# A decoder layer on eight cores: ScalarE writes the weights' magnitudes and the softmax bias, with new instruction lists

## The chip, the cores and the metric

One Trainium2 chip, eight NeuronCores, each with one sequence of the batch and all the weights. The metric is the device time of the slowest core in microseconds, over several runs of the same program.

## The reference, cut

For each of 8 sequences x is 256 tokens by 256, in f32. Three blocks, each adding to x:

```python
# attention: 16 heads of 64, inputs = layernorm(x)
scores = triu(K @ Q.T / 8); scores = where(scores == 0, float_min, scores)
attn = softmax(scores, -1)
delta = mean over heads of (diagonal(attn) * (inputs @ WV_down)) @ WV_up
x = x + inputs + delta
# cross: the matrix of each token is picked among 8 by its clipped layer number
x = x + einsum("bsd,sod->bso", layernorm(x), ctx[layer_number])
# feed-forward, NVFP4: blocks of 16 values share an e4m3 scale
def fake_quant(w, global_scale):
    amax = max(abs(block of 16))
    sc8 = e4m3(clip(amax / 6 * global_scale, 0, 448)); dq = sc8 / global_scale
    return fp4_round(block / dq) * dq
x = x + quant_linear(silu(quant_linear(h, gate)) * quant_linear(h, up), down)
```

The global scale of a weight is 448 * 6 / max(abs(w)), so all of a weight's block maxima must be known before any of its values is quantised.

## The kernel before, in words

Each engine has a list of steps written out by hand (the calls at the end of each block function), and semaphores tie the lists together. A step that waits holds up everything behind it in its list. Tokens come in two halves of 128; half 1 is called FIRST and goes ahead.

**SP** issues the loads and then the transposing DMAs of the quantised weights (transpose_weights, L297).

**VectorE** normalises x (L863), then takes the maxima of gate and up (weight_amax, L899, one reduction over 2048 columns by blocks of 16 that lie 64 bytes apart, and a small one, L901). PE spreads a weight's maximum over the partitions (spread_maxima, L674), VectorE reads it (weight_max, L906), makes the block scales (weight_scales), and goes chunk by chunk through the six half weights: quotients (weight_quotients, L966, into w_y, which has two buffers), and, after rounding, the clip and the scale (weight_finish, L955 and L958). Between them stand softmax(half, m): two subtractions of the masked scores (L880), two row minima (L886) and the bias for the exponential (L889). Then come the diagonal, the attention weights, the value scaling, the sums with two more layer norms (add_attention L1010, add_cross L1017), the quantisation of x (x_scales, quantise_x) and of the hidden values (hidden_scales, hidden_quotients, hidden_round), and the last addition (add_ffn, L1059).

**ScalarE** copies results out of PSUM (project L469, copy_scores L477, copy_value L489), takes the exponentials (L483), widens the attention weights (L499), and does the two passes of rounding that it has (weight_magic, L505 and L506).

**GpSimd** multiplies keys by queries for the diagonal (product, L381), makes clipped layer numbers (find_layers, L358 to L361) and eight masks (mask_layers, L365), adds and subtracts in the rounding of the weights (weight_round, L388 and L390, half a chunk a step), and masks the tokens for the cross block (tokens_of_layer, L371, 8 per half). It also has the inverse deviation (rstd, L339) and scale_input (L345).

**PE** projects keys and queries (L606, eight pairs, two PSUM buffers, so that project(k) waits for ScalarE's copy of k - 2), computes scores (L643, L646), diagonals (L653), values, the spreads, the cross block (L714), gate and up (L735), the transposition of the hidden values (transpose_hidden, L749) and down (L761).

Waits that matter around the change: weight_quotients(w) from w = 2 waits until both halves of round w - 2 are done, since they share a buffer:

```python
if w >= 2:
    dve.wait_ge(w_rounded, 2 * w - 2)
```

copy_diagonal waits for all eight diagonals, scale_input(h) feeds x_scales(h), and PE's down(h, j) waits for ScalarE's copy of transpose_hidden(h, j).

## Time and profile before

| | us |
|---|---|
| median of 3 runs | 124.32 (124.29 to 124.51) |
| the profiled execution | 124.52 |
| its span on the slowest core (core 7) | 122.7 |
| spans of the eight cores | 119.8 to 122.7 |
| VectorE busy | 97.9 |
| PE busy | 81.1 |
| GpSimd busy | 67.6 |
| ScalarE busy | 54.2 |

The span goes from a core's first to its last instruction; the time of the execution has 1.8 us more. Busy time says how much an engine did, not whether anybody waited for it; for that one reads the idle pieces in a timeline and who ended them. In the views DVE is VectorE, ACT is ScalarE, POOL is GpSimd and L899 is line 899 of the kernel. An f32 matmul shows as two records.

### The profile page before, as it was taken

How to read it: one execution, taken by the hardware profiler on the slowest of the kernel's cores; microseconds unless marked ns; L12 is line 12 of the kernel's file. 1: busy time of each engine (PE TensorE's matmuls, PEld its weight loads, DVE VectorE, ACT ScalarE, POOL GpSimd, SP SyncE). 2: the span in 40 equal slices, each digit the busy share in tenths (PEclk: the TensorE clock that was granted, in tenths of full speed). 3: DMA queues.
4: the chain of work that ended last, by engine and by line, in shares of the span. 5: the costliest groups of instructions: out<-in, count | busy, mean ns of one | idle time of the engine just before them, and what ended most of it. 6: DMA issues, size and time to landing. Idle time of an engine off the chain costs nothing.

```text
span 122.7 us, 1341 instructions; the slowest of 8 cores (119.8 to 122.7 us)
## 1 busy us (share of the span) xinstructions
PE 81.1 (66%) x400; PEld 60.3 (49%) x400; DVE 97.9 (80%) x197; ACT 54.2 (44%) x127; POOL 67.6 (55%) x83
## 2 busy tenths in 40 slices
PE   4867219999997891599566797998666075010571
PEld 4855218868786580467344666786542021010340
DVE  0516988999999959599999993926978999999961
ACT  4013000369789895639798640100017376031330
POOL 5302000999999999990049999999912008600000
PEclk9999955899999999657999999999999955555577
DMA  3999899800000999900000040000590000004002
GB/s 85 217 286 288 315 350 329 297 19 0 0 3 3 155 347 296 296 24 0 0 0 0 0 86 0 0 0 0 115 146 0 0 0 0 3 0 86 0 7 78
DMA packets 8503, 11.75 MB, mean 96 GB/s; under 512 B 6576, under 2 KB 6960, under 8 KB 7600
## 3 DMA queue, kind: packets, MB, share of 16 engines
q1 hardware_dynamic: 8496, 11.67, 34.7%
q8 instruction: 3, 0.05, 0.2%
q14 instruction: 4, 0.03, 0.2%
HBM read 9.83 MB, written 0.26 MB: 82 GB/s over the span
## 4 chain that ended last, share of the span: by engine, by line
POOL 43%; DVE 16%; DMA 13%; PE 9%; issue 9%; ACT 3%; SPq 3%; POOLq 0%; DVEq 0%
DMA layers_in<-layers 13%; POOL T L371 10%; POOL w_y L388 8%; POOL ffn_raw L390 7%; POOL kq_prod L381 6%; POOL layer_mask L365 6%; PE bank L606 4%; DVE bank L1039 2%; PE bank L761 2%; DVE h_s L1040 2%; DVE bank L951 2%; DVE kq L977 2%; DVE bank L976 1%; PE bank L643 1%; POOL ln_rstd L339 1%
## 5 line engine op out<-in xcount | busy, mean ns | idle before, releaser
L388 POOL TENSOR_TENSOR w_y<-w_y,w_m 128x512 f32<-128x512 f32 x12 | 14.3, 1192 | 15.4 <-ACT w_m L506 15.3
L606 PE MATMUL bank<-xnT,wkq_raw 128*128 128x256 f32 x64 | 16.8, 419 | 0.7 <-ACT xnT L465 0.7
L714 PE MATMUL bank<-ctx_sb,T 128*128 128x256 f32 x64 | 14.6, 381 | 1.5 <-POOL T L371 1.4
L390 POOL TENSOR_TENSOR ffn_raw<-w_y,w_m 128x512 bf16<-128x512 f32 x12 | 14.8, 1232 | 0.9
L483 ACT ACTIVATE T<-T,row_bias 128x128 f32<-128x128 f32 (+1 forms) x32 | 14.2, 446 | 2.5 <-DVE row_bias L889 2.5
L606 PEld LDWEIGHTS bank<-xnT,wkq_raw 128*128 128x128 f32 x64 | 13.3, 214 | 2.9 <-ACT xnT L465 0.9
L899 DVE TENSOR_REDUCE w_s<-ffn_raw 128x128 f32<-128x2048 f32 x3 | 10.9, 3639 | 3.6 <-DMA ffn_raw<-gate_w 3.6
L714 PEld LDWEIGHTS bank<-ctx_sb,T 128*128 128x128 f32 x64 | 11.9, 190 | 3.7 <-issue 2.2
L371 POOL TENSOR_TENSOR T<-xn2T,layer_mask 128x256 f32<-128x256 f32 x16 | 12.0, 783 | 0.0
L469 ACT ACTIVATE kq<-bank 128x512 f32<-128x512 f32 x8 | 4.7, 591 | 15.6 <-PE bank L606 15.6
L381 POOL TENSOR_TENSOR kq_prod<-kq 128x256 f32<-128x256 f32 x8 | 8.6, 1079 | 4.7 <-ACT kq L469 4.5
L698 PE MATMUL bank<-wo_sb,vT 128*128 128x256 f32 x32 | 7.9, 390 | 3.0 <-DVE vT L1005 3.0
L749 PE MATMUL bank<-ident_b,kq 128*128 128x128 bf16 x16 | 2.2, 286 | 11.1 <-DVE kq L958 11.1
L606 PE MATMUL bank<-xnT,wv_raw 128*128 128x256 f32 x32 | 9.5, 450 | 0.0
L966 DVE TENSOR_TENSOR w_y<-ffn_raw,w_s 128x1024 f32<-128x1024 f32 x6 | 9.2, 1541 | 0.1
L643 PE MATMUL bank<-kq 64*128 64x128 f32 (+1 forms) x64 | 7.6, 369 | 1.6 <-ACT kq L469 1.5
L698 PEld LDWEIGHTS bank<-wo_sb,vT 128*128 128x128 f32 x32 | 5.7, 189 | 4.8 <-DVE vT L1005 2.9
L365 POOL TENSOR_SCALAR layer_mask<-layer_no 128x256 bf16<-128x256 f32 x8 | 7.6, 959 | 0.3
L749 PEld LDWEIGHTS bank<-ident_b,kq 128*128 128x128 bf16 x16 | 1.3, 122 | 13.1 <-DVE kq L958 13.1
L880 DVE SCALAR_TENSOR_TENSOR T<-T,bank 128x512 f32<-128x512 f32 x12 | 7.6, 678 | 0.0
L886 DVE TENSOR_REDUCE row_min<-T 128x2 f32<-128x512 f32 (+1 forms) x12 | 7.6, 674 | 0.0
L606 PEld LDWEIGHTS bank<-xnT,wv_raw 128*128 128x128 f32 x32 | 6.9, 227 | 1.0
(128 smaller groups left out, 172.9 us busy)
## 6 DMA issues: line engine op xcount, KB each, us to landing
wkq_raw<-wkq SPq DMA_DIRECT2D x4, 512.0 KB, 13.5
ctx_sb<-ctx_t SPq DMA_DIRECT2D x2, 1024.0 KB, 9.6
ffn_raw<-gate_w SPq DMA_DIRECT2D x1, 1024.0 KB, 8.5
ffn_raw<-up_w SPq DMA_DIRECT2D x1, 1024.0 KB, 11.8
wv_raw<-wv_down SPq DMA_DIRECT2D x1, 1024.0 KB, 16.0
ffn_raw<-down_w SPq DMA_DIRECT2D x1, 1024.0 KB, 18.8
wo_sb<-wv_up SPq DMA_DIRECT2D x1, 1024.0 KB, 9.5
x_all<-x SPq DMA_DIRECT2D x1, 257.0 KB, 3.0
```

What stands on the lines that cost most here:

```text
L365: nc.gpsimd.tensor_scalar(layer_mask[:, i], layer_no[:, 0], float(i), None, ALU.is_equal).then_inc(masks_ready, 1)
L371: nc.gpsimd.tensor_tensor(xm[h][:, l], xn2T[:, h], layer_mask[:, l, half_rows(h)].unsqueeze(1).to_broadcast([P, EC, P]), ALU.mult).then_in ...
L381: nc.gpsimd.tensor_tensor(kq_prod[:, k], kq[:, k, 0], kq[:, k, 1], ALU.mult).then_inc(prod_ready, 1)
L388: nc.gpsimd.tensor_tensor(w_y[:, w % 2, piece(g)], w_y[:, w % 2, piece(g)], w_m[:, w % 2, piece(g)], ALU.add).then_inc(w_sum, 1)
L390: nc.gpsimd.tensor_tensor(wq4(n, f)[:, piece(g)], w_y[:, w % 2, piece(g)], w_m[:, w % 2, piece(g)], ALU.subtract).then_inc(w_rounded, 1)
L483: e = nc.scalar.activation(T(half, u)[:, i], T(half, u)[:, i], ACT.Exp, bias=row_bias[:, half, h:h + 1], scale=-EXP_SCALE, accum_out=row_s ...
L606: m = nc.tensor.matmul(dst, w[:, c], xnT[:, c], start=(c == 0), stop=(c == EC - 1))
L643: nc.tensor.matmul(banks[j][:, i * width:(i + 1) * width], kq[rows, k, 0, half_rows(half)], kq[rows, k, 1, first:S], start=(i == 0), stop= ...
L698: m = nc.tensor.matmul(delta_ps[h], vT[:, p, half_rows(h)], wo_sb[:, p], start=(p == 0), stop=(p == PAIRS - 1))
L714: m = nc.tensor.matmul(y_ps[h], xm[h][:, l, c], ctx_sb[:, l, c], start=(l == 0 and c == 0), stop=(l == L - 1 and c == EC - 1))
L899: step(nc.vector.tensor_reduce(w_s[:, n, 0].rearrange("p (a n) -> p a n", n=nb), by_block(ffn_raw[:, n], nb).rearrange("p a k n -> p a n k ...
L966: nc.vector.tensor_tensor(by_block(w_y[:, w % 2], nb), by_block(ffn_raw[:, n, chunk(f)], nb), spread(w_s[:, n, INV, chunk_blocks(f)], nb), ...
```

## The change

**ScalarE writes magnitudes.** A new tile w_abs (128 x 2048, f32), and weight_abs(n, f) on ScalarE: the absolute values of one half weight, 1024 columns, written so that the 16 values of a block lie side by side. VectorE's weight_amax(n) now waits for each half and reduces it on its own, 64 blocks of 16 neighbouring values; then the small reduction as before. A half of w_abs is written again for the next weight once VectorE has taken it.

**ScalarE makes the bias.** The multiplication of L889 is taken off VectorE's list; ScalarE does it in bias(half, m), a step of its own that waits for the minima.

**New lists.** All five lists are written in another order. The words that came with the change say that the layer numbers load ahead of up; in SP's list they come behind it. The loads: down comes ahead of the third key-query group, then the layer numbers, the first ctx half, the last key-query group, wv and wo. Bytes ahead of the layer numbers are as many as before: down (1 MB) is there in place of wv (1 MB).

```diff
+        w_abs = sb("w_abs", [P, 2 * CHUNK])
@@ SP
             load_gate_up(1)
             load_wkq(1)
+            load_down()
             load_wkq(2)
+            load_layers()
+            load_ctx(0)
+            load_wkq(3)
             load_wv()
-            load_layers()
-            load_down()
-            load_wkq(3)
+            load_wo()
             transpose_weights(0)
             load_ctx(1)
...
@@ ScalarE
+            def bias(half, m):
+                at = SCORES.index((half, m))
+                act.wait_ge(min_ready, 2 * at + 2)
+                n = (4, 8)[half]
+                nc.scalar.mul(row_bias[:, half, n * m:n * m + n], row_min[:, half, n * m:n * m + n], EXP_SCALE).then_inc(bias_ready, 1)
...
+            def weight_abs(n, f):
+                act.wait_ge(w_in[n], 16)
+                if n:
+                    act.wait_ge(w_abs_taken[n - 1], f + 1)
+                nb = blocks(n)
+                out = w_abs[:, chunk(f)].rearrange("p (a n k) -> p a k n", n=nb, k=BLOCK)
+                nc.scalar.activation(out, by_block(ffn_raw[:, n, chunk(f)], nb), ACT.Abs).then_inc(w_abs_ready[n], 1)
...
             copy_tokens()
+            weight_abs(0, 0)
+            weight_abs(0, 1)
             project(0)
+            weight_abs(1, 0)
+            weight_abs(1, 1)
             project(1)
             project(2)
+            weight_abs(2, 0)
+            weight_abs(2, 1)
             project(3)
             project(4)
...
@@ VectorE
-                dve.wait_ge(min_ready, 2 * at + 2)
-                n = (4, 8)[half]
-                nc.vector.tensor_scalar(row_bias[:, half, n * m:n * m + n], row_min[:, half, n * m:n * m + n], EXP_SCALE, None, ALU.mult).then_inc(bias_ready, 1)
...
             def weight_amax(n):
-                dve.wait_ge(w_in[n], 16)
                 nb = blocks(n)
-                step(nc.vector.tensor_reduce(w_s[:, n, 0].rearrange("p (a n) -> p a n", n=nb), by_block(ffn_raw[:, n], nb).rearrange("p a k n -> p a n k"),
-                                             AX.X, ALU.max, apply_absolute_value=True))
+                for f in range(2):
+                    dve.wait_ge(w_abs_ready[n], f + 1)
+                    last = nc.vector.tensor_reduce(w_s[:, n, 0, chunk_blocks(f)], w_abs[:, chunk(f)].rearrange("p (b k) -> p b k", k=BLOCK), AX.X, ALU.max)
+                    last.then_inc(w_abs_taken[n], 1)
+                dve.wait_ge(w_abs_taken[n], 2)
                 nc.vector.tensor_reduce(wmax[:, 0, n:n + 1], w_s[:, n, 0], AX.X, ALU.max).then_inc(amax_done, 1)
```

VectorE's list from the first softmax to the attention sum now reads (new order): softmax(1,0), softmax(0,0), weight_amax(2), weight_quotients(2), softmax(0,1), weight_finish(0), softmax(1,1), weight_quotients(3), softmax(0,2), copy_diagonal, weight_finish(1), shift_diagonal(1), weight_max(2,1), attention_weights(1), weight_scales(2,1), scale_values(1,0), softmax(0,3), scale_values(1,1), output_scales, shift_diagonal(0), weight_finish(2), attention_weights(0), add_attention(1). Quotients 4 and 5 come behind it. ScalarE's weight_magic(3), before behind the last score copy but for the exponentials, now follows diagonal_exp(1). In the hidden stage VectorE has hidden_product(0,0) ahead of hidden_quotients(1,1), and hidden_quotients(0,0) and hidden_round(0,0) ahead of hidden_quotients(0,1) and hidden_round(1,1).

Three places show how instructions move. First PE's list behind the first two projections; wkq_raw rows are projections, wmax rows the spreads of gate's and up's maxima, the pair_sel row is diagonal(0). Before:

```order
L606 MATMUL bank<-xnT,wkq_raw 128x256 x8
L674 MATMUL bank<-ident,wmax 128x128
L653 MATMUL bank<-pair_sel,kq_prod 128x2 x2
L674 MATMUL bank<-ident,wmax 128x128
L606 MATMUL bank<-xnT,wkq_raw 128x256 x12
```

With the change:

```order
L636 MATMUL bank<-xnT,wkq_raw 128x256 x8
L704 MATMUL bank<-ident,wmax 128x128
L636 MATMUL bank<-xnT,wkq_raw 128x256 x4
L704 MATMUL bank<-ident,wmax 128x128
L636 MATMUL bank<-xnT,wkq_raw 128x256 x8
```

project(2), the row of four, has moved ahead of up's spread, and diagonal(0) is gone from here.

Second, GpSimd's list from the last layer-number operation on; kq_prod are products, layer_mask masks, xs the residual, and the pairs of w_y and ffn_raw the halves of rounds 0 and 1. Before:

```order
L361 TENSOR_SCALAR layer_no<-layer_no 128x256
L381 TENSOR_TENSOR kq_prod<-kq 128x256 x2
L365 TENSOR_SCALAR layer_mask<-layer_no 128x256 x2
L381 TENSOR_TENSOR kq_prod<-kq 128x256
L376 TENSOR_TENSOR xs<-x_all,xn 128x512
L388 TENSOR_TENSOR w_y<-w_y,w_m 128x512
L390 TENSOR_TENSOR ffn_raw<-w_y,w_m 128x512
L388 TENSOR_TENSOR w_y<-w_y,w_m 128x512
L390 TENSOR_TENSOR ffn_raw<-w_y,w_m 128x512
L381 TENSOR_TENSOR kq_prod<-kq 128x256 x2
L388 TENSOR_TENSOR w_y<-w_y,w_m 128x512
L390 TENSOR_TENSOR ffn_raw<-w_y,w_m 128x512
```

With the change:

```order
L364 TENSOR_SCALAR layer_no<-layer_no 128x256
L368 TENSOR_SCALAR layer_mask<-layer_no 128x256 x4
L384 TENSOR_TENSOR kq_prod<-kq 128x256
L379 TENSOR_TENSOR xs<-x_all,xn 128x512
L384 TENSOR_TENSOR kq_prod<-kq 128x256 x2
L391 TENSOR_TENSOR w_y<-w_y,w_m 128x512
L393 TENSOR_TENSOR ffn_raw<-w_y,w_m 128x512
L391 TENSOR_TENSOR w_y<-w_y,w_m 128x512
L393 TENSOR_TENSOR ffn_raw<-w_y,w_m 128x512
L368 TENSOR_SCALAR layer_mask<-layer_no 128x256 x2
L384 TENSOR_TENSOR kq_prod<-kq 128x256
L391 TENSOR_TENSOR w_y<-w_y,w_m 128x512
```

Four masks now stand ahead of the first round and two more, later another two, ahead of the halves of round 1; one product, the seventh, has moved behind it.

Third, the end of PE's list; kq rows with ident_b are transposes of hidden values, four a step, and downT rows are down, four a step. Before:

```order
L735 MATMUL bank<-upT,xqT 128x512 x2
L749 MATMUL bank<-ident_b,kq 128x128 x8
L761 MATMUL bank<-downT,kq 128x256 x4
L749 MATMUL bank<-ident_b,kq 128x128 x4
L761 MATMUL bank<-downT,kq 128x256 x8
L749 MATMUL bank<-ident_b,kq 128x128 x4
L761 MATMUL bank<-downT,kq 128x256 x4
```

With the change:

```order
L765 MATMUL bank<-upT,xqT 128x512 x2
L779 MATMUL bank<-ident_b,kq 128x128 x12
L791 MATMUL bank<-downT,kq 128x256 x8
L779 MATMUL bank<-ident_b,kq 128x128 x4
L791 MATMUL bank<-downT,kq 128x256 x8
```

Before, one down(1, j) stood between the transposes and two ahead of the last; now three transposes come first, and down(0,0) stands with down(0,1) behind the last transposition.

## Rows read from the trace of the kernel before

**Rows 1.** The page: busy time by engine, granted clock by slice, chain by engine
```profile
PE 81.1 (66%) x400; PEld 60.3 (49%) x400; DVE 97.9 (80%) x197; ACT 54.2 (44%) x127; POOL 67.6 (55%) x83
...
PEclk9999955899999999657999999999999955555577
...
POOL 43%; DVE 16%; DMA 13%; PE 9%; issue 9%; ACT 3%; SPq 3%; POOLq 0%; DVEq 0%
```

**Rows 2.** Timeline of VectorE: start us, us, engine line operation [idle before]
```profile
10.13 3.60 DVE L899 TENSOR_REDUCE w_s<-ffn_raw 128x128 f32<-128x2048 f32 x1 [3.60 <-DMA ffn_raw<-gate_w]
...
13.97 3.56 DVE L899 TENSOR_REDUCE w_s<-ffn_raw 128x128 f32<-128x2048 f32 x1
...
18.74 0.42 DVE L906 TENSOR_REDUCE wmax<-bank 128x2 f32<-128x256 f32 x1 [0.89 <-PE bank L674]
...
27.52 3.75 DVE L899 TENSOR_REDUCE w_s<-ffn_raw 128x128 f32<-128x2048 f32 x1
...
32.70 1.27 DVE L886 TENSOR_REDUCE row_min<-T 128x4 f32<-128x512 f32 x2
...
38.58 2.17 DVE L966 TENSOR_TENSOR w_y<-ffn_raw,w_s 128x1024 f32<-128x1024 f32 x1
...
44.84 0.61 DVE L955 TENSOR_SCALAR ffn_raw<-ffn_raw 128x1024 bf16<-128x1024 bf16 x1 [1.24 <-POOL ffn_raw L390]
...
48.68 1.22 DVE L966 TENSOR_TENSOR w_y<-ffn_raw,w_s 128x1024 f32<-128x1024 f32 x1
...
51.58 0.19 DVE L981 COPY dg<-bank 128x32 f32<-128x32 f32 x1 [1.49 <-PE bank L653]
...
67.11 0.42 DVE L1010 SCALAR_TENSOR_TENSOR res<-bank,xs 128x256 f32<-128x256 f32 x1
...
117.85 0.42 DVE L958 TENSOR_TENSOR kq<-kq,h_s 128x512 bf16<-128x512 bf16 x1
...
120.05 0.48 DVE L1059 SCALAR_TENSOR_TENSOR res<-bank,sc,res 128x256 f32<-128x256 f32 x1 [1.38 <-PE bank L761]
```

**Rows 3.** Timeline of GpSimd, 21 to 89 us
```profile
21.20 0.67 POOL L358 CAST layer_no<-layers_in 128x256 f32<-128x256 int32 x1 [9.84 <-DMA layers_in<-layers]
...
25.15 3.04 POOL L381 TENSOR_TENSOR kq_prod<-kq 128x256 f32<-128x256 f32 x2
28.16 1.68 POOL L365 TENSOR_SCALAR layer_mask<-layer_no 128x256 bf16<-128x256 f32 x2
...
43.65 1.16 POOL L390 TENSOR_TENSOR ffn_raw<-w_y,w_m 128x512 bf16<-128x512 f32 x1
...
62.85 1.16 POOL L388 TENSOR_TENSOR w_y<-w_y,w_m 128x512 f32<-128x512 f32 x1 [7.68 <-ACT w_m L506]
...
65.32 2.20 POOL L365 TENSOR_SCALAR layer_mask<-layer_no 128x256 bf16<-128x256 f32 x2
...
70.68 3.72 POOL L371 TENSOR_TENSOR T<-xn2T,layer_mask 128x256 f32<-128x256 f32 x4
...
86.18 2.55 POOL L371 TENSOR_TENSOR T<-xn2T,layer_mask 128x256 f32<-128x256 f32 x4
```

**Rows 4.** Groups by line and form: count | busy us, mean ns | idle before
```profile
L899 DVE TENSOR_REDUCE w_s<-ffn_raw 128x128 f32<-128x2048 f32 x3 | 10.9, 3639 | 3.6 <-DMA ffn_raw<-gate_w 3.6
...
L505 ACT ACTIVATE w_m<-w_y 128x1024 bf16<-128x1024 f32 x6 | 6.4, 1062 | 0.5 <-DVE w_y L966 0.5
...
L889 DVE TENSOR_SCALAR row_bias<-row_min 128x4 f32<-128x4 f32 x4 | 1.5, 378 | 0.1
```

**Rows 5.** DMA issues of 2.5 to 3.0 us: KB, us to landing
```profile
wkq_raw<-wkq SPq DMA_DIRECT2D x1, 512.0 KB, 13.1
```

**Rows 6.** Timeline of PE: projections, and the last stage
```profile
51.41 3.76 PE L606 MATMUL bank<-xnT,wv_raw 128*128 128x256 f32 x8
...
114.50 1.06 PE L761 MATMUL bank<-downT,kq 128*128 128x256 bf16 x4
...
119.41 0.61 PE L761 MATMUL bank<-downT,kq 128*128 128x256 bf16 x4 [0.68 <-ACT kq L532]
```

More of the change, by code:

```diff
@@ L193, in decoder_layer @@
         act_step = sem("act_step")
+        w_abs_ready = [sem(f"w_abs_ready{n}") for n in range(3)]
+        w_abs_taken = [sem(f"w_abs_taken{n}") for n in range(3)]
         wT_in = [sem(f"wT_in{w}") for w in range(6)]
@@ L434, in _ @@
             tokens_of_layer(1, 6)
+            weight_round(4, 0)
             tokens_of_layer(1, 7)
+            rstd(1, 0)
             tokens_of_layer(0, 0)
@@ L446, in _ @@
             tokens_of_layer(0, 7)
-            rstd(1, 0)
             rstd(2, 0)
@@ L571, in _ @@
             widen_attention(1, 1)
+            copy_scores(0, 6)
+            bias(0, 2)
             copy_scores(0, 7)
-            weight_magic(3)
+            exp(0, 3)
             exp(0, 4)
             exp(0, 5)
+            bias(0, 3)
             exp(0, 6)
@@ L773, in _ @@
             spread_maxima(0)
-            diagonal(0)
+            project(2)
             spread_maxima(1)
-            project(2)
             project(3)
@@ L781, in _ @@
             project(5)
-            diagonal(1)
+            diagonal(0)
             project(6)
             scores(0, 1)
-            project(7)
+            diagonal(1)
             diagonal(2)
             diagonal(3)
+            project(7)
             value(0)
+            scores(1, 1)
+            spread_maxima(2)
+            value(1)
+            scores(0, 2)
             diagonal(4)
-            scores(1, 1)
-            scores(0, 2)
-            value(1)
+            value(2)
             diagonal(5)
             diagonal(6)
-            spread_maxima(2)
             diagonal(7)
-            value(2)
+            value(3)
             scores(0, 3)
-            value(3)
             spread_attention(1, 0)
@@ L832, in _ @@
             transpose_hidden(1, 0)
+            transpose_hidden(0, 0)
             transpose_hidden(1, 1)
             down(1, 0)
-            transpose_hidden(0, 0)
             down(1, 1)
+            transpose_hidden(0, 1)
             down(0, 0)
-            transpose_hidden(0, 1)
             down(0, 1)
```

98 lines of the change are left out of this document (49 added, 49 removed).

## The prediction

> **What bounds the kernel now.** The page comes first. VectorE is busiest, 97.9 us of a span of 122.7, yet the chain that ended last runs through GpSimd for 43% and has 13% of DMA, which is the landing of the layer numbers at its start [rows 1, 3]. So two engines hand the bound to each other, and a saving on one counts only until it meets the other. The timelines show where. VectorE idles until gate_w lands, then takes its maxima: 3.60 us for gate and the same for up, begun 0.2 us after the small maximum of gate [rows 2]. GpSimd can't begin its four layer-number operations before 21.20, and from 25.15 it is busy without a gap until 55; the second half of weight round 1 ends at 44.8 [rows 3]. VectorE idles 1.24 us for that round and 1.49 us for the last diagonal, which waited for a product of GpSimd [rows 2]. GpSimd then idles 7.68 us for ScalarE's w_m of chunk 3 [rows 3].
>
> **The magnitudes.** The three reductions of L899 take 3639 ns each [rows 4]. The new ones read 1024 columns side by side. The nearest rows are the 512-column reductions of the score minima, 1.27 us for two [rows 2]: 0.6 us each when pipelined, hence 1.2 us for 1024 columns, 2.4 us for a weight; at the old rate of 1.78 ns per column it would be 3.64. I take 2.4, since the inner stride is now 1. On ScalarE come six passes of 128x1024. The nearest row is L505, 1062 ns [rows 4]; the upper bound is what VectorE paid per column for the same 64-byte hops, 1.8 us. I take 1.06.
> The Trainium skill (SBUF — State Buffer, Door 1: The DMA port swizzle) speaks against this edit: each access that crosses to a new 16-byte line pays a penalty, and the new writes go 64 bytes apart. By it the passes would be near the 1.8 us bound; by the row they are 1.06 us. The sum below is the same by both.
> For gate: 10.13, two passes, the second reduction, 0.3 for the small maximum: 13.8 in place of 14.06. For up, landing just before 13.97: 13.97 + 2.1 + 1.2 + 0.3 = 17.6 in place of 17.9. **But PE's list now has project(2) ahead of up's spread.** Its weights land at 2.57 + 13.1 = 15.7 [rows 5]; the granted clock stands at 0.5 (the 1.2 GHz level) in the sixth and seventh slice, 15.3 to 21.5, after PE had been nearly idle from 11.6 [rows 1]. A projection is eight records, and eight such, begun at 51.41 in a slice at 0.5, took 3.76 us [rows 1, 6]. So project(2) runs to 19.4, and VectorE gets the spread maxima near 20.1, not 18.74: 1.3 us later. If the clock were full, project(2) would take half of that and end near 17.6, and nothing be lost. Even passes of 1.8 us (up ready at 19.1) would hide behind project(2).
> From there VectorE has its scales and two quotients (18.74 to 27.52, 8.8 us [rows 2]), so 28.9; two softmax steps of 2.45 and the down maxima, 2.7 instead of 3.8 + 0.3: it is ready for quotient 2 near 36.4, where before that quotient began at 38.58.
>
> **GpSimd's list.** Quotient 2 must wait for round 0 and quotient 3 for round 1, as they reuse w_y. Before, from 25.15 to the end of round 1 there were six products, two masks, the residual and two rounds: 19.6 us. Now there are five products and eight masks. A product is 0.7 us free of conflict, a mask 0.82 (1.68 for two) [rows 3]. So -0.7 + 6 x 0.86 = +4.5. Something comes off: two products beside VectorE's quotients 0 and 1 took 3.04 us, 0.8 more for each quotient; two masks beside quotient 4 took 2.20, only 0.5 more for one [rows 3]. Masks now stand beside three quotients, so I give back 3 x 0.3, say 1.0. Round 1 ends at 44.8 + 3.5 = 48.3. VectorE, done with softmax(1,1) by about 45.3, idles 3 us, and quotient 3 starts at 48.3, before at 48.68 [rows 2]. **The early savings of VectorE (1.4 of down's maxima, five biases, the idle 1.24) are spent in that wait.** Bounds: no conflicts at all gives 45.9; masks at 1.1, as beside quotient 4, and nothing given back gives 50.7.
> What the Trainium skill says (GPSIMD Engine Reference, 1. Specifications) is that GpSimd shares its SBUF interfaces with VectorE and contends with VectorE instructions that have two SBUF inputs. By that rule taken whole, masks beside quotients wait as long as products do.
>
> **From quotient 3 to the first half's attention sum.** Before, 48.68 to 67.11, 18.4 us [rows 2]. Out of this stretch go the wait of 1.49 for the diagonal, quotient 4 (1.4) and three biases (about 0.5; each 378 ns for the small form [rows 4]); into it come finish 1 (1.3), finish 2 (1.1) and the output scales (1.3). Sum +0.3, which with the 0.4 gained gives the same 67.1. ScalarE's biases cost it 0.2 us each and lie in its gaps there; without that cover each would delay an exponential by as much.
>
> **Tokens.** Before, round 3 ran to 69.96 and held rstd and the first token product, at 70.68 [rows 3], though the tokens had been transposed and copied by 69.8. Round 3 now ends long before: 0.8 us earlier. But rstd(1,0) and one more token product, 0.64 as in 2.55 for four [rows 3], together 1.2, now stand ahead of scale_input(1): +0.4, and with one token product fewer beside VectorE's small x scales, -0.7. Sum -0.3. The cross of half 1 ends earlier too, since three of its layers, not four, wait behind the second transposition, but VectorE then waits for round 4.
>
> **The tail.** VectorE has the same work from 91 us to its last round and hides the swaps. Behind it, before, PE did the last transposition at once, ScalarE copied (0.6), PE finished with four records in 0.61, and the last addition came at 120.05, 1.8 us after the end of the last round, 117.85 + 0.42 [rows 2, 6]. Now down(1,0) and down(1,1) start only after transpose_hidden(1,1), which needs the round before last, and down(0,0) stands behind the last transposition. At the 1.2 GHz level four records of down take 1.06 us [rows 6]; the granted clock was 0.5 up to 116.6 and 0.7 on the mean of the last two slices, after PE had worked with one short pause from 114.1 [rows 1]. PE's work before the end is thinner now, so I take 1.2 GHz: transposition 0.6, two downs 2.1, against 2.1 of VectorE's round: PE is 0.7 late, then 0.5, then down(0,0) 1.06 where the copy took 0.6, then 1.06 or 0.6. Together 2.8 to 3.2 us for 1.8: **+1.0**. If the clock rises as before: 0.
>
> **Sum:** 0 - 0.3 + 1.0 = +0.7. The profiled execution took 124.52 us (span 122.7 and 1.8 around it), 0.2 above the median of 124.32; on the median: **125.0 us**. The own range of this case is 124.4 to 125.8. A measurement of this kernel can tell about 0.2% (0.25 us) from no change.
>
> **Rivals.** *GpSimd doesn't hold VectorE up* (0.30). The masks cost 0.82 and meet no conflict, round 1 ends at 45.9, and VectorE keeps its lead: -2.4 instead of -0.4, so -2.0 more, and with the tail +0.7 - 2.0: 123.0 (122.4 to 123.8). For it: VectorE loses 5 us of work; against it: free of conflict the list of before would take 16.5 us from 25.15 (six products, two masks, the residual at 1.24, eight rounding operations at 1.16 with their gaps of 0.07), and it took 19.6; the two products alone show 1.6 of the 3.1. *The tail costs nothing* (0.13): the clock is back at 2.4 GHz, and only the -0.3 stays: 124.0, half of it inside 0.2%. *Masks stall whole behind quotients* (0.12), ending slower still: each mask that meets a quotient waits it out, so 1.0 isn't given back, and the masks of 4 and 5 beside quotient 2 lose 0.7 more: +1.7 on the forecast, 126.7. It decides as soon as round 1 ends after 49 us. This is the contention that the cited rule of the Trainium skill would give. *The change doesn't do what its words say*: they put the layer numbers ahead of up, which would let GpSimd begin some 7 us earlier; the list has them behind up, two key-query groups and down, as many bytes as before, so their landing stays at 21.1. That is read off the list, and has no chance of its own.
>
> **How the numbers follow.** Forecast 0.45, GpSimd free 0.30, free tail 0.13, masks stalled 0.12. Faster: 0.30 + 0.06 = 0.36. Same: 0.07 + 0.05 for the low edge of the forecast = 0.12. Slower: 0.52. Range 122.6 to 126.8: it takes in the rivals below and above up to their prices; 2 in 10 stay out.
>
> **What would show it.** Right: a new idle of about 3 us on VectorE ahead of quotient 3, released by GpSimd; round 1 ending near 48.3; the spread maxima read after 19.5; the second reductions near 1.2 us; over 2.5 us between VectorE's last round and its last addition. Wrong: quotient 3 starting before 47 us or after 49.5; a granted clock near 1 in the last 4 us; layer numbers landing before 20.

## The result and the profile after

The changed kernel takes 129.13 us in the median of four runs (128.44 to 129.57), beside 124.41 (124.29 to 125.87) for the kernel before: a ratio of 1.035, 95% interval 1.026 to 1.044. It is slower, as forecast, but by 4.7 us and not by 0.7, and outside the range. The profiled execution took 128.44 us (span 126.7, core 6), 3.92 more than the profiled one of before. Some executions of a kernel run some per cent longer, with the cores of one die slower at a lower granted clock: all ratios leave them out, and of kernel 1 below, whose profiled execution was such a one, the table shows only the cores 0 to 3 of the other die.

The timeline of VectorE in the changed kernel (start, duration, line, operation, and in brackets the idle time ahead and what released it) holds the account:

```profile
12.40 1.22 DVE L927 TENSOR_REDUCE w_s<-w_abs 128x64 f32<-128x1024 f32 x1 [5.39 <-ACT w_abs L517]
...
20.27 0.43 DVE L935 TENSOR_REDUCE wmax<-bank 128x2 f32<-128x256 f32 x1 [0.58 <-PE bank L704]
...
37.42 1.23 DVE L995 TENSOR_TENSOR w_y<-ffn_raw,w_s 128x1024 f32<-128x1024 f32 x1 [0.60 <-POOL ffn_raw L393]
...
48.99 1.73 DVE L995 TENSOR_TENSOR w_y<-ffn_raw,w_s 128x1024 f32<-128x1024 f32 x1 [3.68 <-POOL ffn_raw L393]
...
53.12 0.81 DVE L984 TENSOR_SCALAR ffn_raw<-ffn_raw 128x1024 bf16<-128x1024 bf16 x1
53.97 1.52 DVE L987 TENSOR_TENSOR ffn_raw<-ffn_raw,w_s 128x1024 bf16<-128x1024 bf16 x1
...
59.19 0.29 DVE L975 SCALAR_TENSOR_TENSOR w_s<-w_s 128x128 f32<-128x128 f32 x1
59.40 1.25 DVE L976 TENSOR_TENSOR w_s<-w_s 128x128 bf16<-128x128 f32 x1
60.68 0.95 DVE L977 RECIPROCAL w_s<-w_s 128x128 f32<-128x128 f32 x1
61.67 1.26 DVE L947 TENSOR_SCALAR w_s<-w_s,sc 128x128 f32<-128x128 f32 x1
...
70.33 0.42 DVE L1039 SCALAR_TENSOR_TENSOR res<-bank,xs 128x256 f32<-128x256 f32 x1 [0.88 <-PE bank L728]
...
121.11 0.42 DVE L987 TENSOR_TENSOR kq<-kq,h_s 128x512 bf16<-128x512 bf16 x1
...
123.97 0.48 DVE L1088 SCALAR_TENSOR_TENSOR res<-bank,sc,res 128x256 f32<-128x256 f32 x1 [1.66 <-PE bank L791]
```

Against [rows 2]: quotient 3 starts at 48.99 (before 48.68), the sum of half 1 at 70.33 (67.11), the last addition at 123.97 (120.05). So 0.3 us are lost up to quotient 3 (VectorE's fourth weight_quotients, counted from 0), **2.9 between quotient 3 and the sum**, nothing in the next stretch up to the x quotient (22.06 us in both), nothing from there to the last round (29.1 in both), and 0.7 in the tail (2.44 for 1.78). That makes 3.9.

GpSimd's timeline shows what stands behind the first two:

```profile
20.76 0.40 POOL L361 CAST layer_no<-layers_in 128x256 f32<-128x256 int32 x1 [5.41 <-DMA layers_in<-layers]
...
24.56 4.29 POOL L368 TENSOR_SCALAR layer_mask<-layer_no 128x256 bf16<-128x256 f32 x4
...
37.47 2.81 POOL L368 TENSOR_SCALAR layer_mask<-layer_no 128x256 bf16<-128x256 f32 x2
...
44.03 1.77 POOL L368 TENSOR_SCALAR layer_mask<-layer_no 128x256 bf16<-128x256 f32 x2
...
47.80 1.15 POOL L393 TENSOR_TENSOR ffn_raw<-w_y,w_m 128x512 bf16<-128x512 f32 x1
...
59.20 1.30 POOL L391 TENSOR_TENSOR w_y<-w_y,w_m 128x512 f32<-128x512 f32 x1 [2.69 <-ACT w_m L524]
60.58 1.16 POOL L393 TENSOR_TENSOR ffn_raw<-w_y,w_m 128x512 bf16<-128x512 f32 x1
61.69 1.16 POOL L391 TENSOR_TENSOR w_y<-w_y,w_m 128x512 f32<-128x512 f32 x1
62.92 1.16 POOL L393 TENSOR_TENSOR ffn_raw<-w_y,w_m 128x512 bf16<-128x512 f32 x1
```

All eight masks stand ahead of round 1, which ends at 48.95, and quotient 3 starts then. Round 3 runs from 59.20 to 64.08. Before, it began at 62.85, when VectorE was already at work on the scores [rows 3]. Now two of the small scale operations of down lie beside it, and each takes 1.25 us for 0.29.

PE's timeline shows the end of the stretch, and also that the third projection, which stands between the two spreads, was short:

```profile
16.06 1.89 PE L636 MATMUL bank<-xnT,wkq_raw 128*128 128x256 f32 x8
...
63.80 6.49 PE L728 MATMUL bank<-wo_sb,vT 128*128 128x256 f32 x16 [1.60 <-DVE vT L1034]
```

From the page, the granted clock in 40 slices (3.17 us each) and the two groups of the new operation:

```profile
PEclk9976999999999997568555999999997555555559
...
L927 DVE TENSOR_REDUCE w_s<-w_abs 128x64 f32<-128x1024 f32 x6 | 7.2, 1214 | 7.2 <-ACT w_abs L517 7.2
...
L517 ACT ACTIVATE w_abs<-ffn_raw 128x1024 f32<-128x1024 f32 x6 | 11.1, 1948 | 2.3 <-DMA ffn_raw<-gate_w 2.3
```

The projection between the spreads ran at the full level of 2.4 GHz, and from the twenty-first to the twenty-third slice, 63 to 73 us, the clock stands at 0.5, the 1.2 GHz level, where before it was full from 58 us on [rows 1]. ScalarE's passes take 1.95 us, somewhat above the bound of 1.8 and not at the 1.06 of the forecast; VectorE's reductions take 1.21, as forecast.

### The profile page after: what moved, and what is told of

Same layout as the page of the kernel before. It is cut to its first block, busy times and chain, and to the rows that moved or that the text cites. A ratio compares the mean times of both kernels' runs of the same rounds, so it can differ in the third digit from the quotient of the medians.

```text
span 126.7 us, 1352 instructions; the slowest of 8 cores (124.6 to 126.7 us)
## 1 busy us (share of the span) xinstructions
PE 84.9 (67%) x400; PEld 62.4 (49%) x400; DVE 95.1 (75%) x194; ACT 65.3 (52%) x139; POOL 67.5 (53%) x83
## 4 chain that ended last, share of the span: by engine, by line
POOL 38%; DVE 22%; issue 17%; DMA 13%; PE 4%; SPq 3%; ACT 2%; POOLq 0%; DVEq 0%
DMA layers_in<-layers 13%; POOL T L374 7%; POOL w_y L391 7%; POOL layer_mask L368 7%; POOL ffn_raw L393 6%; POOL kq_prod L384 3%; PE bank L791 3%; POOL ln_rstd L342 3%; DVE bank L1068 2%; DVE ffn_raw L987 2%; DVE bank L980 2%; DVE h_s L1069 2%; DVE kq L1006 2%; SPq L273 2%; DVE bank L1005 1%
## 5 line engine op out<-in xcount | busy, mean ns | idle before, releaser
L391 POOL TENSOR_TENSOR w_y<-w_y,w_m 128x512 f32<-128x512 f32 x12 | 14.5, 1206 | 10.3 <-ACT w_m L524 10.3
L393 POOL TENSOR_TENSOR ffn_raw<-w_y,w_m 128x512 bf16<-128x512 f32 x12 | 14.6, 1217 | 0.9
L927 DVE TENSOR_REDUCE w_s<-w_abs 128x64 f32<-128x1024 f32 x6 | 7.2, 1214 | 7.2 <-ACT w_abs L517 7.2
L342 POOL TENSOR_TENSOR ln_rstd<-ln_var,minus_half 128x1 f32<-128x1 f32 x6 | 4.4, 736 | 15.0 <-DVE ln_var L899 12.0
L517 ACT ACTIVATE w_abs<-ffn_raw 128x1024 f32<-128x1024 f32 x6 | 11.1, 1948 | 2.3 <-DMA ffn_raw<-gate_w 2.3
L995 DVE TENSOR_TENSOR w_y<-ffn_raw,w_s 128x1024 f32<-128x1024 f32 x6 | 8.4, 1418 | 4.3 <-POOL ffn_raw L393 4.3
L384 POOL TENSOR_TENSOR kq_prod<-kq 128x256 f32<-128x256 f32 x8 | 7.2, 917 | 8.2 <-ACT kq L472 8.1
L728 PE MATMUL bank<-wo_sb,vT 128*128 128x256 f32 x32 | 10.2, 488 | 1.6 <-DVE vT L1034 1.6
L728 PEld LDWEIGHTS bank<-wo_sb,vT 128*128 128x128 f32 x32 | 7.9, 253 | 3.7 <-issue 2.0
L368 POOL TENSOR_SCALAR layer_mask<-layer_no 128x256 bf16<-128x256 f32 x8 | 8.7, 1102 | 0.4
L673 PE MATMUL bank<-kq 64*128 64x128 f32 (+1 forms) x64 | 6.9, 343 | 2.3 <-ACT kq L472 2.2
L528 ACT ACTIVATE x_m<-x_all 128x256 bf16<-128x256 f32 x2 | 0.8, 417 | 14.2 <-DVE x_all L980 14.2
L910 DVE SCALAR_TENSOR_TENSOR T<-T,bank 128x512 f32<-128x512 f32 x12 | 7.6, 676 | 0.0
```

What stands on the lines that cost most here:

```text
L342: nc.gpsimd.tensor_tensor(ln_rstd[:, i, h:h + 1], ln_var[:, i, h:h + 1], minus_half[:, 0:1], ALU.pow).then_inc(ln_ready[i][h], 1)
L368: nc.gpsimd.tensor_scalar(layer_mask[:, i], layer_no[:, 0], float(i), None, ALU.is_equal).then_inc(masks_ready, 1)
L384: nc.gpsimd.tensor_tensor(kq_prod[:, k], kq[:, k, 0], kq[:, k, 1], ALU.mult).then_inc(prod_ready, 1)
L391: nc.gpsimd.tensor_tensor(w_y[:, w % 2, piece(g)], w_y[:, w % 2, piece(g)], w_m[:, w % 2, piece(g)], ALU.add).then_inc(w_sum, 1)
L393: nc.gpsimd.tensor_tensor(wq4(n, f)[:, piece(g)], w_y[:, w % 2, piece(g)], w_m[:, w % 2, piece(g)], ALU.subtract).then_inc(w_rounded, 1)
L517: nc.scalar.activation(out, by_block(ffn_raw[:, n, chunk(f)], nb), ACT.Abs).then_inc(w_abs_ready[n], 1)
```

## The experiments

Each kernel is the changed one, or kernel 4 or 13 of the table, with one or more steps put back or moved; all compute the whole layer. The table gives the ratio to the kernel before, and for the eight cores of the profiled execution the lowest and highest of: the start of quotient 3, the stretch from there to the sum of half 1, the next one up to the x quotient, and the tail from VectorE's last round to its last addition (us). Between x quotient and last round lie 29.1 us in all rows, on three cores of kernel 13 29.6. One more, 12, has its result in the text.

| kernel | ratio (95%) | quotient 3 | to the sum | to x | tail |
|---|---|---|---|---|---|
| before | 1 | 46.8-48.7 | 16.8-18.5 | 21.7-22.3 | 1.8-2.4 |
| changed | 1.035 (1.026-1.044) | 48.4-49.0 | 20.4-21.3 | 22.0-22.3 | 2.0-2.5 |
| 2 maxima on VectorE | 1.034 (1.030-1.037) | 48.7-49.4 | 20.4-21.5 | 22.0-22.3 | 2.1-2.4 |
| 3 tail lists of before | 1.038 (1.035-1.041) | 48.5-50.3 | 20.4-21.6 | 22.0-22.3 | 2.0-2.5 |
| 5 lists alone | 1.025 (1.019-1.032) | 47.3-49.2 | 20.7-21.6 | 22.0-22.3 | 2.0-2.5 |
| 8 magnitudes in place | 1.028 (1.022-1.035) | 47.4-49.3 | 20.4-21.6 | 22.0-22.3 | 2.1-2.4 |
| 4 operations alone | 0.995 (0.989-1.000) | 48.2-50.1 | 16.4-16.8 | 21.8-22.2 | 1.8-2.4 |
| 16 the same again | 0.996 (0.991-1.002) | 48.1-49.9 | 16.4-17.6 | 21.8-22.2 | 1.8-2.4 |
| 1 masks late (cores 0 to 3) | 1.012 (1.006-1.017) | 45.7-46.3 | 20.7-21.5 | 22.0-22.3 | 2.0-2.3 |
| 7 layer numbers first | 1.019 (1.012-1.026) | 46.8-48.1 | 20.6-21.6 | 22.0-22.3 | 2.1-2.5 |
| 6 round 3 late | 1.022 (1.014-1.031) | 48.3-49.4 | 19.7-19.8 | 22.0-22.4 | 2.0-2.5 |
| 13 both late (1 and 6) | 1.002 (0.998-1.006) | 45.4-47.0 | 19.5-20.9 | 22.0-22.9 | 2.0-2.5 |
| 14 and VectorE's middle | 1.039 (1.031-1.046) | 48.2-50.0 | 19.1-20.6 | 22.5-25.8 | 2.1-2.5 |
| 9 three steps behind | 1.080 (1.075-1.084) | 48.3-49.8 | 21.1-22.2 | 26.2-27.7 | 2.1-2.5 |
| 10 scales behind too | 1.043 (1.039-1.047) | 48.2-49.0 | 16.3-16.4 | 27.3-28.2 | 2.4-2.5 |
| 11 before's lists, w_m of 3 early | 1.026 (1.022-1.030) | 48.4-49.2 | 20.4-22.5 | 21.4 | 1.8-2.4 |
| 15 4 and layers first | 0.990 (0.982-0.998) | 49.2-50.7 | 16.4-16.8 | 21.8-22.2 | 1.8-2.4 |

### Is it the operations or the lists?

**4 and 16: both operations on ScalarE, with the lists of before.** ScalarE gets the passes two at a time behind copy_tokens, project(0) and project(3), and each bias ahead of the exponential that needs it.

> Both new operations on ScalarE, but all five lists as before (magnitude passes behind copy_tokens, project(0) and project(3), each bias ahead of the first exponential that needs it). If the lists make the loss: near the kernel before, 123.5 to 125. If the operations make it (ScalarE's passes of 1944 ns delay the projections' copies and with them GpSimd's products): 127 or more.

> The lists of before with both operations on ScalarE, again, in more rounds: alone it gave 0.9945 [0.9893, 0.9996]. If the operations gain by themselves, 0.990 to 0.997 with an interval that leaves out 1; if that was the spread of the runs, 0.998 to 1.002.

Measured 0.995 and 0.996: no loss. A gain isn't shown: the first interval ends just below 1, the second, from more executions, takes 1 in. **5: the new lists with the operations of before** (maxima and bias on VectorE).

> The kernel before (maxima from the raw weights and biases on VectorE) with the five new lists. The lists of before with the new operations gave 0.5% less than the kernel before, and the masks account for some 2% of the 3.5%. Theory M+L (the lists make the whole loss, the operations gain a little): 129.5 to 130.5, with the same wait at quotient 3. Rival (the operations are bad only within these lists): 127 or less.

Measured 1.025, with the long stretch to the sum: between the two forecasts, and its interval overlaps that of the changed kernel. The wait at quotient 3 isn't the same, as was expected, but 1.24 us on all eight cores for 3.68 on most: without the two operations on ScalarE VectorE comes later and waits less. So most of the loss lies in the lists; whether some 1% comes from having the operations within these lists isn't told apart from the spread. **2: the maxima on VectorE again, the rest as changed.**

> The changed kernel with the old maxima: VectorE reduces 2048 columns from the raw weights, no passes of magnitudes on ScalarE; biases on ScalarE and new lists stay. Theory A (six passes of 1944 ns cost the early part): the spread maxima are read near 19, 1.3 us earlier, and the time falls by 1 us or more, 128. Theory M: that lead and the 1.4 us that the down maxima cost more on VectorE both vanish in the wait at quotient 3: 129.1 within 0.4.

Measured 1.034 for 1.035. The maxima are a matter of indifference: their spread is read at 18.8 to 19.8 us, for 19.7 to 20.5, and VectorE gives the lead back in the wait for GpSimd at quotient 3, 3.68 us in both kernels. **8: magnitudes left where they are read**, so that ScalarE writes side by side and VectorE's half reductions read in steps of 64 bytes:

```diff
-                out = w_abs[:, chunk(f)].rearrange("p (a n k) -> p a k n", n=nb, k=BLOCK)
+                out = by_block(w_abs[:, chunk(f)], nb)
```

> The changed kernel with ScalarE's magnitudes written in the order in which they are read, and VectorE's reductions over blocks 64 bytes apart again, on half weights. Prices: a pass falls from 1944 ns to about 1.06 us, a reduction rises from 1.22 to 1.82. For a weight that is 1.8 us less on ScalarE and 1.2 more on VectorE: the spread maxima come 0.5 to 1 us earlier. Theory M: hidden in the wait at quotient 3, the time stays within 0.4 of 129.1. Theory A: 1 us less.

Its groups by tile (minimum, median and maximum in ns):

```profile
L517 ACT ACTIVATE w_abs<-ffn_raw x6: 1040/1057/1057, 10.0 to 20.7; 128x1024 f32<-128x1024 f32 x6
L927 DVE TENSOR_REDUCE w_s<-w_abs x6: 1859/1882/1925, 11.1 to 34.5; 128x64 f32<-128x1024 f32 x6
```

The same pass takes 1057 ns when its writes are side by side, 1948 when they go 64 bytes apart; on VectorE the same change costs 1882 for 1214. The hop is paid once, on whichever engine has it, and the time (1.028) is not told apart from the changed kernel's.

### What holds quotient 3: the masks

**1: GpSimd's list of before up to rstd(1, 1)**; two masks ahead of round 0, four behind round 1, two in round 3. The products move back with them.

> The changed kernel with GpSimd's list of before up to rstd(1,1): two masks ahead of round 0, four behind round 1, two before the last half of round 3. Theory M (the masks ahead of round 1 hold VectorE): round 1 of the weights ends near 44, quotient 3 starts near 45 and not at 49, and most of it reaches the end: 3 to 4 us less than the changed kernel, 125 to 126. Theory L (the place of finish 1, output scales and finish 2 in VectorE's list, with the contention there, makes the loss): the wait at quotient 3 goes but the sum of half 1 comes less than 1 us earlier: 128 to 129. Theory A (the slow ScalarE passes): no change, 129.

```diff
-            mask_layers(0)
-            mask_layers(2)
             product(1)
-            attention_residual()
             product(2)
+            mask_layers(0)
             product(3)
+            attention_residual()
...
-            mask_layers(4)
-            mask_layers(6)
...
             product(6)
             weight_round(1, 1)
+            mask_layers(2)
+            mask_layers(4)
```

Measured 1.012: 2.3% of the 3.5. Quotient 3 starts 2.2 to 2.9 us earlier on cores 0 to 3, and without a wait. The stretch behind it grows by up to 0.9 us there, as VectorE now comes to the diagonal before PE has it and waits 0.55 to 1.15 us. VectorE's timeline on core 1:

```profile
46.15 1.21 DVE L995 TENSOR_TENSOR w_y<-ffn_raw,w_s 128x1024 f32<-128x1024 f32 x1
...
50.92 0.19 DVE L1010 COPY dg<-bank 128x32 f32<-128x32 f32 x1 [1.15 <-PE bank L683]
```

**7: layer numbers loaded ahead of up**, as the words of the change have it.

> The changed kernel with the load of the layer numbers ahead of up, as the words of the change have it: 128 KB ahead of 1 MB. Theory M: GpSimd makes the masks while it would idle (layer numbers land near 10.5), all eight or at least four before 20; round 1 ends near 44 in place of 49, the wait at quotient 3 goes, the time falls by 3 us or more, below 126. Rival (GpSimd's list puts the masks behind product(1), which waits for kq and for up's landing anyway, and the later conflicts eat the lead): 128.

```diff
+            load_layers()
             load_gate_up(1)
```

Measured 1.019, nearer to the rival than to the 3 us of theory M; quotient 3 waits 1.64 us instead of 3.68. GpSimd has the layer numbers 5 us earlier, yet most of that isn't used, as GpSimd then waits for the first w_m:

```profile
15.46 0.40 POOL L361 CAST layer_no<-layers_in 128x256 f32<-128x256 int32 x1
...
32.40 1.15 POOL L391 TENSOR_TENSOR w_y<-w_y,w_m 128x512 f32<-128x512 f32 x1 [6.20 <-ACT w_m L524]
```

### What lengthens the stretch to the sum

**6: ScalarE's w_m of chunk 3 behind copy_scores(0, 7) again**, so that GpSimd's round 3 comes late.

> The changed kernel with weight_magic(3) where ScalarE had it before, behind copy_scores(0,7), so that GpSimd's round 3 no longer stands beside VectorE's weight_scales(2,1), two of whose operations took 1.25 us for 0.28. Theory C (that conflict and the late widening cost 2 to 3 us between quotient 3 and the sum of half 1): that stretch falls from 21.3 us to 19 and the time to 127. Rival (the conflicts only move to the operations behind, and PE is still slow there): 0.5 us or less.

```diff
             diagonal_exp(1)
-            weight_magic(3)
...
             copy_scores(0, 7)
+            weight_magic(3)
```

Measured 1.022, with an interval that overlaps the changed kernel's, and 19.8 us on all eight cores for 20.4 to 21.3. L976 and L947 are back at 0.28 and 0.29 us there. But the rival is right in part: the late round 3 now meets finish 2, whose clip (L984) takes 1.39 us on all eight cores for 0.42 in the changed kernel, and L957 takes 0.47 or 0.48 for 0.22: 1.2 of the 1.9 us saved are given back. Core 3, VectorE and GpSimd:

```profile
65.68 1.39 DVE L984 TENSOR_SCALAR ffn_raw<-ffn_raw 128x1024 bf16<-128x1024 bf16 x1
```

```profile
65.60 1.19 POOL L393 TENSOR_TENSOR ffn_raw<-w_y,w_m 128x512 bf16<-128x512 f32 x1
```

What is gained besides is the wait for PE at the sum, which cores 4 and 6 of the changed kernel had (0.87 and 0.88 us). **13: 1 and 6 together.**

> The changed kernel with two of its lists mended at once: GpSimd's masks where they stood before, and ScalarE's w_m of chunk 3 behind copy_scores(0, 7) again. Alone they gave 2.3% (ratio 1.0116) and 1.3% (1.0221) of 3.5%. If they are two separate causes, they add up: ratio 0.995 to 1.003, with quotient 3 starting at 45.4 to 47.6 us and the stretch from there to the sum of half 1 at 19.8 or below. If they are two ways to spend the same wait (round 3 later only helps where quotient 3 is late), the ratio stays at 1.010 to 1.015.

Measured 1.002: 2.3% and 1.3% add up to 3.3 of the 3.5. **These two moves account for the loss in time.** They don't restore the course of before: the stretch to the sum is still 19.5 to 20.9 us for 16.8 to 18.5, and it is paid for by a quotient 3 that starts 1.4 to 1.7 us earlier than before. On core 1 two rows of VectorE and two of GpSimd show that round 3 does little harm where it begins now:

```profile
59.60 1.28 DVE L910 SCALAR_TENSOR_TENSOR T<-T,bank 128x512 f32<-128x512 f32 x2
60.79 1.27 DVE L916 TENSOR_REDUCE row_min<-T 128x2 f32<-128x512 f32 x2
```

```profile
60.64 1.16 POOL L391 TENSOR_TENSOR w_y<-w_y,w_m 128x512 f32<-128x512 f32 x1 [5.67 <-ACT w_m L524]
61.87 1.16 POOL L393 TENSOR_TENSOR ffn_raw<-w_y,w_m 128x512 bf16<-128x512 f32 x1
```

The subtractions of the scores (L910, with PSUM as one input) and the minima take as long beside the rounding as without it, and finish 2 (L984 at 0.41 us) falls beside masks, not beside the rounding as in kernel 6. **11: the opposite test: kernel 4, which loses nothing, with this one step early.**

> The kernel with the lists of before and both operations on ScalarE (0.5% under the kernel before), with weight_magic(3) moved ahead of diagonal_exp(1), where ScalarE idles 3 us. GpSimd's idle of 5 us goes and rounds no longer hold the tokens (0.7 us); but round 3 then stands beside VectorE's weight_scales(2,1). If the conflict costs as in the changed kernel (1.9 us), nothing is gained: within 0.5 of the run with the lists of before. Without it: 1 us less.

```diff
+            weight_magic(3)
             diagonal_exp(1)
...
             copy_scores(0, 7)
-            weight_magic(3)
```

Measured 1.026, against 0.995 and 0.996: **one step of two ScalarE passes, put into a gap where ScalarE was idle, costs 3%**, 4 to 6 us of the stretch. VectorE's timeline on core 3:

```profile
56.67 0.17 DVE L1025 TENSOR_SCALAR dg_t<-row_min 128x16 f32<-128x16 f32 x1 [2.17 <-ACT T L492]
56.88 1.01 DVE L1026 TENSOR_TENSOR row_sum<-row_sum,dg_t 128x16 f32<-128x16 f32 x1
...
59.83 1.27 DVE L974 TENSOR_TENSOR w_s<-w_s 128x128 f32<-128x128 f32 x1
61.13 1.20 DVE L975 SCALAR_TENSOR_TENSOR w_s<-w_s 128x128 f32<-128x128 f32 x1
...
71.49 0.42 DVE L1039 SCALAR_TENSOR_TENSOR res<-bank,xs 128x256 f32<-128x256 f32 x1 [1.70 <-PE bank L728]
```

Three things come together on this core: the exponentials behind it come late (2.17 us of wait, since L1025 needs their sums), small operations fall beside the rounding (1.01, 1.27 and 1.20 us for 0.17, 0.29 and 0.29), and PE's projections of the values run at the 1.2 GHz level, for which VectorE waits 1.70 us. That is 2.17 + 2.73 + 1.70 = 6.6 us for the 6.1 by which the stretch is longer here than in kernel 4 (22.5 for 16.4), which has a collision of its own (L1025, 1.10 us). The windows of 60 to 70 us show the last (PE's busy time and records first, the granted clock behind the GpSimd column); kernel before, changed kernel, kernel 13 and kernel 11 in turn:

```profile
60.00:70.00 10.00, 6.66 (x36) 4.84 (x35) 9.72 (x21) 8.47 (x25) 6.75 (x7) 1.00 0.00 0
```

```profile
60.00:70.00 10.00, 8.14 (x24) 6.51 (x24) 9.10 (x21) 7.55 (x28) 3.92 (x4) 0.53 0.00 0
```

```profile
60.00:70.00 10.00, 6.50 (x28) 5.23 (x27) 9.17 (x26) 7.18 (x26) 8.17 (x8) 0.84 0.13 26
```

```profile
60.00:70.00 10.00, 6.10 (x21) 4.76 (x19) 9.22 (x16) 5.32 (x22) 2.10 (x2) 0.53 0.00 0
```

What the low clock costs by itself can be read off two cores of kernel 11, which come to the same place at the same time. PE on core 0 and on core 3:

```profile
64.67 5.15 PE L728 MATMUL bank<-wo_sb,vT 128*128 128x256 f32 x16 [3.96 <-DVE vT L1034]
```

```profile
64.71 6.75 PE L728 MATMUL bank<-wo_sb,vT 128*128 128x256 f32 x16 [3.90 <-DVE vT L1034]
```

From 64 to 70 us the granted clock was 0.70 on core 0 and 0.50 on core 3; VectorE waits for nothing at the sum of core 0 and reaches it 20.9 us after quotient 3, on core 3 after 22.5. So the low clock costs 1.6 us there, and the rest of the loss is there without it. In the changed kernel it is the same in small: over 60 to 70 us cores 4 and 6 had 0.53, wait 0.9 us and take 21.3, the six others had 0.60 to 0.67, wait 0.35 us or not at all and take 20.4 to 20.8. Why the clock came back sooner on some cores than on others, no run shows.

### Can VectorE's list mend it?

**9: finish 1, finish 2 and the output scales behind weight_quotients(4)**, out of the stretch.

> The changed kernel with three steps of VectorE's list, weight_finish(1), weight_finish(2) and output_scales, moved behind add_attention(1) and weight_quotients(4). From the sum of half 1 to VectorE's first x quotient the runs so far all took 21.7 to 22.4 us whatever stood there, and from quotient 3 to that sum 16.8 to 18.5 before and 20.4 to 21.3 with the change. Theory L (what the lists put ahead of the sum is paid in full, what they put behind it costs nothing): the stretch ahead of the sum falls by the 2.3 + 1.1 + 1.1 us that these took, less what ScalarE's exponentials and PE then hold (1 to 2 us), the one behind stays: 126 to 127. Theory M2 (the stretch is long because of GpSimd's conflicts, which move to other operations): 128.5 to 129.

```diff
-            weight_finish(1)
...
-            output_scales()
...
-            weight_finish(2)
...
             weight_quotients(4)
+            weight_finish(1)
+            weight_finish(2)
+            output_scales()
             scale_values(0, 1)
```

Measured 1.080. With three steps gone that had taken 4.45 us, the stretch isn't shorter: four operations of down's scale step now fall beside round 3.

```profile
58.10 1.20 DVE L971 TENSOR_SCALAR w_s<-w_s,sc 128x128 f32<-128x128 f32 x1
59.34 1.20 DVE L973 TENSOR_SCALAR w_s<-w_s 128x128 bf16<-128x128 f32 x1
60.58 1.14 DVE L974 TENSOR_TENSOR w_s<-w_s 128x128 f32<-128x128 f32 x1
61.76 1.20 DVE L975 SCALAR_TENSOR_TENSOR w_s<-w_s 128x128 f32<-128x128 f32 x1
...
69.96 0.25 DVE L1027 RECIPROCAL dg_t<-row_sum 128x16 f32<-128x16 f32 x1 [1.50 <-ACT T L492]
```

And the three steps stand ahead of scale_values(0, 1), on which the sum of half 0 hangs: the next stretch grows from 22 to between 26.2 and 27.7 us. That placing was a mistake, and the run says nothing on the steps alone. **10: weight_scales(2, 1) behind the sum too, and scale_values(0, 1) ahead of it.**

> As the last, and weight_scales(2,1) too behind the sum, ahead of weight_quotients(4), with scale_values(0,1) ahead of it. Theory L: 3.4 to 5.3 us more go from the stretch ahead of the sum, until ScalarE's exponentials of softmax(0,3) or PE's value projection (4 us for half 1) end last: 123 to 125. If quotient 4, now later, holds GpSimd's round 4 and the cross block, the stretch behind the sum grows and the time stays above 126.

The stretch falls to 16.3 us on every core, below that of before; but the next one is 27.3 to 28.2, since add_attention(0) stands behind all that was moved, and the whole is 1.043. **12: kernel 11 with scales, quotients 4 and the widening rearranged so that no small operation meets round 3.**

> The last, and in VectorE's list weight_scales(2,1) and weight_quotients(4) behind add_attention(1) and both value scalings of half 0, softmax(0,3) ahead of scale_values(1,0), finish 2, output scales and quotient 5 behind add_attention(0); copy_scores(0,7) next to (0,6); weight_round(4,0) behind all tokens of half 1. Theory L: the sum of half 1 comes 14 us after quotient 3 in place of 16.4, the stretch behind it stays 22: 121.5 to 122.5. If round 4 is then late for the cross block or for finish 4: 123 to 125.

Measured 1.046 (1.041 to 1.051), worse than kernel 11. On cores 4 to 7 the sum does come earlier, 16.0 to 17.7 us after quotient 3, though not the 14 of theory L; the next stretch, expected to stay at 22, is 24.7 us, for 21.4 in kernel 11. **14: kernel 13 with VectorE's list of before from the second quotient to add_attention(0).**

> The kernel of the run above with VectorE's list of before from the second quotient to add_attention(0) too (quotient 4 in the stretch, finish 1 before quotient 3, finish 2 and the output scales behind the sum; the softmax steps in the order of before). If what is left of the loss is that VectorE does finish 1, finish 2 and the output scales (3.7 us) in the stretch for quotient 4, the wait and one finish that left it, the stretch falls from 19.8 to 17.5 us or below and the ratio is 0.3 to 1.5% below that of the run above. If the order is worth nothing once GpSimd's round 3 is late, both are within 0.3%.

Measured 1.039, where 13 has 1.002: both theories fail. The stretch is hardly shorter (19.1 to 20.6 us for 19.5 to 20.9), as VectorE, with copy_diagonal ahead of softmax(0, 2), now waits in it for PE's diagonals. On core 2:

```profile
52.85 0.19 DVE L1010 COPY dg<-bank 128x32 f32<-128x32 f32 x1 [2.80 <-PE bank L683]
```

The loss lies on both sides of that stretch: quotient 3, with finish 1 ahead of it, starts at 48.2 to 50.0 us for 45.4 to 47.0, and the next stretch takes 22.5 to 25.8 us for 22.0 to 22.9 (on core 3 VectorE waits 3.79 us for the sum of half 0 and 6.13 for the cross block, for 2.91 and 3.19 in kernel 13).

### The tail, and the layer numbers first in the lists of before

**3: the lists of the hidden stage as before** on VectorE, ScalarE and PE (down(1, 0) ahead of the second transposition of half 1, hidden_round(0, 0) last but one).

> The changed kernel with the lists of before from hidden_quotients(1,0), silu(0,0) and transpose_hidden(1,0) on, on VectorE, ScalarE and PE. Theory T (down(0,0) behind the last transposition at 1.2 GHz): VectorE's last round to its last addition takes 1.8 us, not 2.4, and the time falls by 0.6 to 0.7: 128.4. Rival: PE's clock at the end is low whatever the list, then the fall is 0.3 or less.

Measured 1.038 and a tail of 2.0 to 2.5 us, as in the changed kernel: the order of the tail costs nothing. The tail before was 1.8 us on four cores and 2.4 on the others, with one list: the last four records of down took 0.61 us on core 7 and 1.04 on core 0, the price at the 1.2 GHz level. **15: kernel 4, with load_layers() ahead of load_gate_up(1).**

> The lists of before with both operations on ScalarE (0.9945 alone), and the layer numbers loaded ahead of up, as the words of the change say. In the changed kernel that was worth 1.5%, as GpSimd held VectorE up at quotient 3 by 3.7 us. Here too GpSimd's round 1 is what quotient 3 waits for, since the maxima come early: the layer numbers land 4 to 5 us earlier, quotient 3 starts 1 to 2 us earlier (before: 46.8 to 48.7), ratio 0.975 to 0.990. Rival: up lands later by the bytes that were put ahead of it, and VectorE's wait for up's maxima grows by what GpSimd gains: 0.993 to 1.000.

Measured 0.990 (0.982 to 0.998), from two executions only, too few to call it faster. And not by the way expected: quotient 3 starts at 49.2 to 50.7, later than before, and GpSimd, which has its layer numbers at 15.52, then waits for ScalarE's copy of a projection:

```profile
15.52 0.40 POOL L361 CAST layer_no<-layers_in 128x256 f32<-128x256 int32 x1
...
24.93 0.72 POOL L384 TENSOR_TENSOR kq_prod<-kq 128x256 f32<-128x256 f32 x1 [4.81 <-ACT kq L472]
```

Its stretch to the sum is 16.4 to 16.8, as in kernel 4, with which its interval overlaps. What the layer numbers add is not shown.

## Why the prediction was right in sign and wrong in size

- **The new passes.** Sized at 1.06 us; they took 1.95. The Trainium skill (SBUF — State Buffer, Door 1: The DMA port swizzle) has each crossing to a new 16-byte line cost extra. The trace agrees in sign: 1948 ns with writes 64 bytes apart, 1057 in kernel 8 with the same writes side by side. It cost no time, as the prediction said of passes of 1.8 us.
- **project(2) at 1.2 GHz until 19.4: wrong, and right in the outcome by luck.** It began at 16.06 and took 1.89 us. The later maxima (second reduction of up from 18.15) took its place, so the spread was read at 20.27, forecast 20.1. Two errors cancelled.
- **GpSimd's list: right in its mechanism, 0.7 us short.** Round 1 ended at 48.95 (48.3), quotient 3 started at 48.99 after 3.68 us of wait (48.3 and 3). The eight masks took 8.9 us, 1.1 each and not 0.86. Runs 2 and 1 confirm that the early savings go into this wait and that the masks make it: with the maxima back on VectorE nothing changes, with the masks late the wait is gone. Two masks beside quotient 2 took 2.81 us, two free of it 1.77: 0.5 more for one.
- **From quotient 3 to the sum: the step that failed.** It was summed to +0.3 and came to +2.9. The terms, from the rows: the work moved in was 4.45 us for 3.7, as finish 1 took 2.3 for 1.3; L976 and L947 took 1.94 more than free; quotient 3 0.5 more than before; a new wait of 0.88 stands at the sum. On the other side 1.5 us of old collisions went (L988 took 1.08 before and 0.18 now, L987 0.73 and 0.17). Added up: 0.3 + 0.75 + 1.94 + 0.5 + 0.88 - 1.5 = 2.9. The sum took each of VectorE's operations at its price free of GpSimd. It had no line for where round 3 goes when ScalarE's w_m of chunk 3 is moved up: the prediction used that move as a gain for the tokens alone, and never laid the rounding beside VectorE's new list. It also took the clock of that stretch as full, as before; the new wait of 0.88 us is for projections at the 1.2 GHz level, and six of the eight cores have it at 0.35 or not at all. Of the collisions only the 1.94 are with round 3; finish 1 met round 2, and quotient 3 a product. And with round 3 late (run 6) 1.2 of the 1.94 come back at finish 2 and L957, so what the move of w_m alone cost is 0.7 us on the cores that don't wait for PE, and 1.6 on the two slowest.
- **The tokens, -0.3: not there.** Both kernels have 22.06 us from the sum to x on the profiled cores.
- **The tail, +1.0.** The profiled cores show +0.7, at the 1.2 GHz level to the end, as the term said. But run 3 gives the same tail with the lists of before, so the reason given (downs behind the second transposition) is wrong. Four cores of the kernel before have the long tail too. What kept the clock low at the end in the others is open, as is what makes the tail 2.0 us or more in every kernel with the new middle.
- **The rivals.** "GpSimd doesn't hold VectorE up" would have quotient 3 near 46; run 1, with the masks away, shows 45.7 to 46.3 on cores 0 to 3, so the mechanism was sound and its condition false. "Masks stall whole" was to decide once round 1 ended after 49; it ended at 48.3 to 49.0, and the larger part of the loss did not lie there. But the contention that this rival drew on came back in the next stretch. The Trainium skill (GPSIMD Engine Reference, 1. Specifications) names VectorE instructions with two SBUF inputs, or in a two-port mode, as those that contend. The trace agrees on L974, L975, L976 and L1026 (0.17 to 0.29 us free, 1.0 to 1.3 beside the rounding); L971, L973 and L947, which read one tile and a scale or a constant, stretched as much, and in which mode they ran no row shows.

Against the sum: 0.3 up to quotient 3 (forecast -0.4 there), 2.9 (+0.3), 0 (-0.3), 0.7 (+1.0): 3.9 for 0.7, and the 0.8 more between the medians lies within the spread of the runs: the profiled execution was the fastest of four.
